# Second experts: the first layer for two batches per matmul, with the loop written out

### What does this kernel compute?

```python
def _L1_ffn_ref(hidden, router_w, router_b, sw1, sb1, sw2, sb2, rw1, rb1, rw2, rb2):
    D, H, E, TOP_K = 128, 256, 8, 2
    flat = hidden.reshape(T, d)
    router_probs = jax.nn.softmax(flat @ router_w + router_b, axis=-1)
    topk_probs, topk_idx = jax.lax.top_k(router_probs, TOP_K)
    weights = jnp.zeros_like(router_probs).at[jnp.arange(T)[:, None], topk_idx].add(topk_probs)
    sh = jax.nn.gelu(flat @ sw1 + sb1, approximate=False)
    shared_out = sh @ sw2 + sb2
    h1 = jax.nn.gelu(jnp.einsum('td,edh->teh', flat, rw1) + rb1[None], approximate=False)
    expert_out = jnp.einsum('teh,ehd->ted', h1, rw2) + rb2[None]
    mixed = jnp.einsum('ted,te->td', expert_out, weights)
    return (shared_out + mixed).reshape(b, s, d)
# in the caller, second block:
#   h = _layernorm(x) * (1 + cb) + sb
#   x = x + gb * _L1_ffn_ref(h, ...)
```

### Which lines change?

- The first layer works on q, a pair of batches: one matmul has 512 columns and makes one tile of 128 hidden units for both batches in one whole bank, so a set of weights is loaded once for two batches. Gelu works on 512 columns.
- The hidden layers of batches 0 and 1 (q = 0) now stand where batch 0 stood, those of batches 2 and 3 (q = 1) where batch 1 stood. Then come the four second layers of q = 0 in a row, then q = 2 and 3 with one second layer after tiles 2, 6, 10 and 14, and the last four second layers in a row.
- The loops over batches in this stage are written out on TensorE, ScalarE and VectorE; the copy `w9c` on GpSimd goes.
- For room, `hid` doubles, the split inputs `h4s` lie in `stack1`, `w9t` in `tabs`, some tiles move into narrower scopes, and the tables are split in `tabs` and `tabs1`, filled by two DMAs.

```diff
-        tabs = sb("tabs", [128, B, 6, C])
+        tabs = sb("tabs", [128, B, 4, C])
+        tabs1 = sb("tabs1", [128, B, 2, C])
...
-        hid = sb("hid", [128, 2, NF1, T])
+        hid = sb("hid", [128, 2, NF1, 2 * T])
...
-        w9t = sb("w9t", [E1 + 1, B * T])
-        w9c = sb("w9c", [E1 + 1, 2, T])
+        w9t = tabs[0:E1 + 1, :, :, :].rearrange("p b a c -> p (b a c)")[:, 0:B * T]
...
-        h4s = sb("h4s", [128, 2, 2, T], F32R)
+        h4s = stack1[:, :, :, :].rearrange("p g w t -> p (g w t)").rearrange("p (i x t) -> p i x t", i=2, x=2)
...
-                gp.dma_start(tabs[:, :, :, :].rearrange("p b a c -> p (b a c)"),
-                             rows_d.rearrange("b x -> (b x)").unsqueeze(0).broadcast_to([128, B * 6 * C])
-                             ).then_inc(s_tabs, 16)
+                for dst, lo, hi in ((tabs, 0, 4 * C), (tabs1, 4 * C, 6 * C)):
+                    gp.dma_start(dst[:, :, :, :].rearrange("p b a c -> p b (a c)"),
+                                 rows_d[:, lo:hi].unsqueeze(0).broadcast_to([128, B, hi - lo])).then_inc(s_tabs, 16)
...
-            gp.wait_ge(f_wtc, 4)
-            for i in range(2):
-                gp.tensor_copy(w9c[:, i, :], w9t[:, T * i:T * (i + 1)]).then_inc(f_wc, 1)
-            with gp.Fori(1, B // 2) as pair:
-                for i in range(2):
-                    b = 2 * pair + i
-                    gp.wait_ge(f_se, NT * (b - 1))
-                    hold(gp)
-                    gp.tensor_copy(w9c[:, i, :], w9t[:, ds(T * b, T)]).then_inc(f_wc, 1)
...
-            def gelus(c, i, f2):
-
-                n = 9 * c + f2
+            def gelu1(q, f):
+
+                n = NF1 * q + f
                 act.wait_ge(f_h, n + 1)
-                for k in range(2):
-                    f = 2 * f2 + k
-                    ins = nc.scalar.activation(hid[:, i, f, :], ps_b[(i + f2) % 2][:, k * T:(k + 1) * T], ACT.Gelu,
-                                               bias=wl("b1b", f, 1))
-                ins.then_inc(f_ge, 1)
+                if f == 0 and q >= 2:
+                    act.wait_ge(f_se, 2 * NT * (q - 1))
+                nc.scalar.activation(hid[:, q % 2, f, :], ps_b[n % 2][:, :], ACT.Gelu,
+                                     bias=wl("b1b", f, 1)).then_inc(f_ge, 1)
...
             def before_last1():
                 act.wait_ge(c_ev, 16 * B)
-                high1(0, 0)
-                high1(1, 1)
-                for f2 in range(NF1 // 2):
-                    gelus(0, 0, f2)
+                high1(0)
+                high1(1)
+                for f in range(NF1):
+                    gelu1(0, f)
...
-            with dve.Fori(0, B // 2 - 1) as pair:
-                for i in range(2):
-                    low1(2 * pair + i + 2, i)
-                    batch1(2 * pair + i, i)
-            for i in range(2):
-                batch1(B - 2 + i, i)
+            low1(2)
+            low1(3)
+            for c in range(B):
+                batch1(c, c % 2)
...
-            def hidden1(c, i, f2):
-                ge(pe, f_ge, 9 * c + f2 - 1)
-                if f2 == 0:
-                    pe.wait_ge(f_xl, c + 1)
-                for k in range(2):
-                    cols = slice((2 * f2 + k) * 128, (2 * f2 + k + 1) * 128)
-                    for wp, xp in ((0, 0), (0, 1), (1, 0)):
-                        ins = mm(ps_b[(i + f2) % 2][:, k * T:(k + 1) * T], w1s[:, wp, cols], h4s[:, i, xp, :],
-                                 start=(wp + xp == 0), stop=(wp == 1))
+            def hidden1(q, f):
+
+                n = NF1 * q + f
+                ge(pe, f_ge, n - 1)
+                if f == 0:
+                    pe.wait_ge(f_xl, q + 1)
+                cols = slice(f * 128, (f + 1) * 128)
+                for wp, xp in ((0, 0), (0, 1), (1, 0)):
+                    ins = mm(ps_b[n % 2][:, :], w1s[:, wp, cols], h4s[:, q % 2, xp, :],
+                             start=(wp + xp == 0), stop=(wp == 1))
                 ins.then_inc(f_h, 1)
...
-                pe.wait_ge(f_wc, c + 1)
-                mm(shared, w9c[:, i, t * 128:(t + 1) * 128], rb2_s[:, :], start=False, stop=True).then_inc(f_se, 1)
-
-            def chunk(c, i, last=False, ahead=True):
-                for f2 in range(NF1 // 2):
-                    if not last and ahead:
-                        hidden1(c + 1, 1 - i, f2)
-                    if f2 in (1, 5):
-                        second(c, i, f2 // 4)
-
-            chunk(0, 0, ahead=False)
-            chunk(1, 1)
-            with pe.Fori(1, B // 2 - 1) as pair:
-                for i in range(2):
-                    chunk(2 * pair + i, i)
-            chunk(B - 2, 0)
-            chunk(B - 1, 1, last=True)
+                mm(shared, w9t[:, c * T + t * 128:c * T + (t + 1) * 128], rb2_s[:, :], start=False,
+                   stop=True).then_inc(f_se, 1)
+
+            for t in range(2 * NT):
+                second(t // NT, t % NT)
+            for q in (2, 3):
+                for f in range(NF1):
+                    hidden1(q, f)
+                    if f in (2, 6, 10, 14):
+                        t = 2 * NT * (q - 1) + (f - 2) // 4
+                        second(t // NT, t % NT)
+            for t in range(NT * (B - 2), NT * B):
+                second(t // NT, t % NT)
```

More of the change, by code:

```diff
@@ L125, in build @@
         s_dum = sem("dummy_set")
-        spread = sb("spread", [128, 128 * F0], BF16)
         b2t = sb("b2t", [128, C])
@@ L153, in build @@
         new_scope()
+        tab8 = sb("tab8", [8, 6, C])
+        gate8 = sb("gate8", [8, 4, C])
+        gpos = sb("gpos", [8, 4, C])
+        gmax = sb("gmax", [8, 4, C])
+        gam8 = sb("gam8", [8, 4, C])
         stack = sb("stack", [128, SLOTS, 2, 2, T], F32R)
@@ L208, in build @@
         new_scope()
+        spread = sb("spread", [128, 128 * F0], BF16)
         h1 = sb("h1", [128, NF0, B * T])
@@ L295, in build @@
         f_h, f_ge = sem("hidden1"), sem("gelu1")
-        f_wc = sem("weights_batch")
         f_se = sem("second_layer")
@@ L549, in body @@
                     if isinstance(c, int) and c == 0:
-                        gp.wait_ge(s_tabs, 16)
+                        gp.wait_ge(s_tabs, 32)
                     gp.tensor_tensor(og[:, :, :], on[:, :, :], tabs[:, ds(c), 0, :].broadcast_to([128, NT, C]),
@@ L838, in body1, with high1 @@
                         nc.scalar.activation(o1t[:, :], ps_m[0][:, 0:T], ACT.Copy).then_inc(c_ots, 1)
-            def gelus(c, i, f2):
-                n = 9 * c + f2
+            def gelu1(q, f):
+                n = NF1 * q + f
                 act.wait_ge(f_h, n + 1)
-                for k in range(2):
-                    f = 2 * f2 + k
-                    ins = nc.scalar.activation(hid[:, i, f, :], ps_b[(i + f2) % 2][:, k * T:(k + 1) * T], ACT.Gelu,
-                                               bias=wl("b1b", f, 1))
-                ins.then_inc(f_ge, 1)
-            def high1(c, i):
-                nc.scalar.activation(h4s[:, i, 0, :], h2t[:, ds(T * c, T)], ACT.Copy).then_inc(f_xh, 1)
+                if f == 0 and q >= 2:
+                    act.wait_ge(f_se, 2 * NT * (q - 1))
+                nc.scalar.activation(hid[:, q % 2, f, :], ps_b[n % 2][:, :], ACT.Gelu,
+                                     bias=wl("b1b", f, 1)).then_inc(f_ge, 1)
+            def high1(q):
+                nc.scalar.activation(h4s[:, q % 2, 0, :], h2t[:, 2 * T * q:2 * T * (q + 1)],
+                                     ACT.Copy).then_inc(f_xh, 1)
             def before_last1():
                 act.wait_ge(c_ev, 16 * B)
-                high1(0, 0)
-                high1(1, 1)
-                for f2 in range(NF1 // 2):
-                    gelus(0, 0, f2)
+                high1(0)
+                high1(1)
+                for f in range(NF1):
+                    gelu1(0, f)
             act.wait_ge(s_h2, B)
@@ L872, in _ @@
             nc.scalar.activation(lg1[:, :, :], lg1[:, :, :], ACT.Exp).then_inc(f_exp, 1)
-            for f2 in range(NF1 // 2):
-                gelus(1, 1, f2)
+            for f in range(NF1):
+                gelu1(1, f)
             for i in range(4):
@@ L878, in _ @@
                                      ACT.Copy).then_inc(f_wtc, 1)
-            high1(2, 0)
-            high1(3, 1)
-            with act.Fori(1, B // 2 - 1) as pair:
-                for i in range(2):
-                    for f2 in range(NF1 // 2):
-                        gelus(2 * pair + i, i, f2)
-                    high1(2 * pair + i + 2, i)
-            for i in range(2):
-                for f2 in range(NF1 // 2):
-                    gelus(B - 2 + i, i, f2)
+            high1(2)
+            high1(3)
+            for q in (2, 3):
+                for f in range(NF1):
+                    gelu1(q, f)
         @block.vector
@@ L1162, in body1 @@
                         nc.vector.tensor_tensor(yg[:, :, :], ps_m[1][:, 0:T].rearrange("p (t c) -> p t c", t=NT),
```

(51 more changed lines are left out.)

### What did one profiled run look like?

The page is one execution under the profiler, slowest core; times in us unless marked ns, Lnnn a source line. Parts: engine busy times, 40 slices in busy tenths (PEclk is TensorE's granted clock), DMA queues, the critical chain, the costliest instruction groups (busy, mean ns, idle before and its releaser), DMA issues.

```text
span 759.7 us, 15838 instructions
## 1 busy us (share of the span) xinstructions
PE 652.3 (86%) x5340; PEld 430.5 (57%) x5340; DVE 523.2 (69%) x1259; ACT 477.0 (63%) x1055; POOL 312.8 (41%) x484
## 2 busy tenths in 40 slices
PE   5786988888898889786598999899899799999995
PEld 3333444444444435375465555565565588989985
DVE  3466799999999715756578888889888334444445
ACT  1015888888888865301287898898899663444331
POOL 2214255355354331037575777777778300000000
PEclk9857999999999996989688999999999889999999
DMA  7306132123223000000210210220120000000000
GB/s 310 86 3 234 28 88 70 47 69 80 58 49 91 4 2 0 1 0 1 56 46 12 56 42 20 53 54 21 41 56 2 1 1 1 15 8 8 7 8 14
DMA packets 17852, 33.07 MB, mean 44 GB/s; under 512 B 4506, under 2 KB 10819, under 8 KB 17268
## 3 DMA queue, kind: packets, MB, share of 16 engines
q1 hardware_dynamic: 17604, 28.97, 14.1%
q0 software_dynamic: 176, 3.17, 1.2%
HBM read 8.95 MB, written 1.07 MB: 13 GB/s over the span
## 4 chain that ended last, share of the span: by engine, by line
PE 50%; DVE 21%; ACT 13%; issue 10%; POOL 4%; DMA 1%; SPq 0%; ACTq 0%; DVEq 0%; POOLq 0%
PE bank L1637 9%; DVE negmax L952 8%; PE bank L1584 6%; PE bank L1320 5%; PE bank L1341 4%; PE bank L1512 4%; ACT prob L789 4%; PE bank L1367 3%; PE bank L1523 3%; PE bank L1423 2%; PE bank L1502 2%; ACT hid L846 2%; DVE negmax L1138 2%; DVE clip L1131 2%; PE bank L1291 2%
## 5 line engine op out<-in xcount | busy, mean ns | idle before, releaser
L952 DVE TENSOR_REDUCE negmax<-bank 128x2 f32<-128x512 f32 x256 | 164.0, 684 | 38.8 <-PE bank L1320 37.9
L671 ACT ACTIVATE probs<-bank 128x512 f32<-128x512 f32 x256 | 139.1, 596 | 41.6 <-PE bank L1327 39.2
L616 POOL TENSOR_TENSOR dec<-clip,w_late 128x512 f32<-128x512 f32 x128 | 139.2, 1093 | 49.0 <-DVE clip L1131 40.4
L789 ACT ACTIVATE prob<-dec,negmax 128x256 f32<-128x256 f32 x256 | 116.6, 510 | 16.4 <-DVE negmax L1138 15.4
L1131 DVE TENSOR_SCALAR clip<-bank 128x512 f32<-128x512 f32 x128 | 87.0, 680 | 30.9 <-PE bank L1502 29.0
L846 ACT ACTIVATE hid<-bank,w_late 128x256 f32<-128x256 f32 x144 | 57.9, 472 | 72.2 <-PE bank L1584 72.0
L1512 PE MATMUL bank<-w_early,prob 128*128 128x128 f32 x512 | 86.9, 294 | 14.7 <-ACT prob L789 14.2
L1320 PEld LDWEIGHTS bank<-stack 32*128 32x128 f32 x512 | 41.3, 192 | 82.2 <-DVE negmax L952 53.4
L1320 PE MATMUL bank<-stack 32*128 32x256 f32 x512 | 67.3, 338 | 22.7 <-DVE negmax L952 16.3
L1138 DVE TENSOR_REDUCE negmax<-dec 128x2 f32<-128x512 f32 x128 | 86.2, 674 | 0.0
L1341 PE MATMUL bank<-probs,v 128*32 128x256 f32 x1024 | 82.8, 396 | 3.3 <-ACT ot L677 3.2
(11 more groups left out here) (229 smaller groups left out, 964.9 us busy)
## 6 DMA issues: line engine op xcount, KB each, us to landing
stack<-hl SPq DMA_DIRECT2D x96, 128.0 KB
stack<-hl SPq DMA_DIRECT2D x128, 64.0 KB, 2.1
w_late<-in_late SPq DMA_DIRECT2D x1, 3379.0 KB, 14.6
tabs<-table_rows POOLq DMA_DIRECT2D x1, 3072.0 KB, 12.2
w_early<-in_early SPq DMA_DIRECT2D x1, 1160.0 KB, 5.2
x_all<-in_x SPq DMA_DIRECT2D x1, 1024.0 KB, 7.3
out<-x_all SPq DMA_DIRECT2D x8, 128.0 KB, 1.9
stack<-zeros SPq DMA_DIRECT2D x32, 16.0 KB
```

Source lines behind the costliest of these rows:

```text
L616: gp.tensor_tensor(dec[:, u % 4, :], clip[:, u % 2, :], wl("decay"), ALU.mult).then_inc(c_mul, 1)
L671: nc.scalar.activation(probs[:, r % 2, j, :], ps_t[n % 3][:, :], ACT.Exp, scale=SCALE0).then_inc(s_exp, 1)
L789: ins = nc.scalar.activation(prob1[:, h % 2, t * T:(t + 1) * T], dec[:, h % 4, t * T:(t + 1) * T], ACT.Exp, bias=negmax1[:, h % 4, t:t + 1])
L952: nc.vector.tensor_reduce(negmax[:, g, w, :, j], ps_s[n % 3][:, :].rearrange("p (t k) -> p t k", t=NT), AX.X, ALU.max, negate=True).then_i ...
```

### What were the times without the change?

| | |
|---|---|
| Time, median of 3 runs | 759.98 us (759.32 to 761.77) |
| Profiled execution: its time / its span | 761.29 us / 759.7 us |
| Mean granted TensorE clock | 0.936 of full speed |
| Busy: PE / PEld / DVE / ACT / POOL | 652.3 / 430.5 / 523.2 / 477.0 / 312.8 us |
| Line 1584, first layer: PE, 432 matmuls | 67.0 us busy |
| Line 1637, second layer: PE, 576 matmuls | 67.2 us busy |
| Line 846, Gelu on ScalarE, 144 instructions | 57.9 us busy |

### What happened to the run time?

The edit saved 0.72% of the run time.

The changed kernel takes 754.96 us (754.02 to 756.49, 4 runs) where the kernel before takes 759.73 us in the same series: ratio 0.9928, 95% interval 0.9906 to 0.995, so 4.8 us faster. The forecast of 748.6 us had the direction and more than twice the size (11.4 us against the first series' median of 759.98); the measured time lies at the upper edge of its range of 741 to 755 us.

A forecast was written before the change was run, and what follows sets the result against it. TensorE was taken to bound the kernel from 602 us on. The terms -22, +5.8, +5.8 and -1 gave net -11.4 us, so 748.6 us, with a range of 741 to 755.

The forecast's parts named there:

- TensorE bounds the last stage: Last stage, from 602 us to the end: TensorE alternates first and second layers almost without idle time; VectorE keeps pace.
- The gain of the wide matmul: First layer on TensorE: 512 columns about 220 ns against 284 for two before; 0.66 us a tile against 0.85 to 0.93.
- The pace of a tile: First layer standing alone: Gelu sets the pace, 0.66 + 0.60 + 0.25 in two banks, 0.76 us a tile; 0.71 between second layers.
- The rival that I named: First layer: 512 columns cost twice 256, hand-over exposed, low clock longer; tile 1.0 us, total 763 us; chance of slower 0.04.
- The 36 tiles between second layers: Tiles of q = 2 and 3: 25.6 us instead of 47.6 us for six batches, -22.
- a wait at the loop's end: Last stage: lost waits at the end of the loop go, -1 us.
- The tiles that moved: First layer ahead of the routing 9.93 to 15.7 us, +5.8; beside it 10.9 to 16.7, +5.8, low clock saving nothing there.
- The split table load has slack: Ahead of the last stage: the split table load, all that the change touches earlier, has slack.

### Why was the prediction right or wrong?

**The main cause of the measured gain.** The changed kernel is 4.8 us faster (759.73 to 754.96). 3.8 us of it are the last stage, and they are Gelu's: one of 512 columns takes 0.69 us where two of 256 took 0.84. With Gelu alone put back to 256 columns the last stage took 157.6 us (157.25 before, 153.4 with the change) and the kernel 759.39; with the matmuls alone put back the stage took 153.6 and the kernel, in the same series, 754.79. The rest lies ahead of the stage, where the split of the table load, alone in the kernel before, brought 760.38 to 757.96 us.

**The direction was right in part by luck.** The forecast drew most of its gain from wider matmuls, which brought nothing. What brought the gain was Gelu's width, which it had only as the pace of the tiles that stand alone, and the table load, which it had put at nothing.

**TensorE bounds the last stage: half right.** It was busy nearly all the time, but where the first layer stands alone what set the pace was a loop through two banks: a bank is filled, emptied by Gelu, and free again. With a third bank for those tiles the kernel took 749.67 us, on a chip where the kernel before took 762.02, and its last stage was 5.8 us shorter than the changed kernel's.

**The gain of the wide matmul: wrong, and the first step that failed.** I divided a merged row, 1.70 us for 12 matmuls, and took the 142 ns for what a matmul costs, weight load included. But such a row also holds the start of the first and the whole length of the last one. Six matmuls of 256 columns and three of 512, from narrow windows at full clock, are the honest pair (kernel before, then the changed one):

```profile
688.40 0.74 PE L1584 MATMUL bank<-h4s,w1s 128*128 128x256 f32 x4
688.40 0.98 PE L1584 MATMUL bank<-h4s,w1s 128*128 128x256 f32 x6
```
```profile
702.72 0.74 PE L1567 MATMUL bank<-stack,w1s 128*128 128x512 f32 x2
702.72 0.97 PE L1567 MATMUL bank<-stack,w1s 128*128 128x512 f32 x3
```

Two more matmuls of 256 columns add 0.24 us, one more of 512 adds 0.23. From six to the twelve of the merged row it is 1.70 - 0.98 = 0.72 us, again 120 ns each, so none of them waited; 0.26 us of the row are its start and end. Columns were the cost all along; the weight loads were hidden. The Trainium skill, page "TensorE: Matmul & The Clock Gate", section "Wait — 56ns, not 53.3ns?", puts start-to-start at the full clock at the columns over 2.4 GHz and about 2.5 ns more: 216 ns for 512 columns, and for 256, by estimate from it, 109 ns. The trace agrees that width brings nothing (2 x 109 against 216), and has both 6 to 10% longer, 120 and 230 to 235 ns, for these f32r matmuls.

**The pace of a tile: mechanism right, size wrong.** I gave the two-bank loop 0.66 + 0.60 + 0.25 us over two tiles, 0.76 a tile. In the changed kernel:

```profile
702.72 3.41 PE L1567 MATMUL bank<-stack,w1s 128*128 128x512 f32 x12
...
703.73 0.69 ACT L835 ACTIVATE hid<-bank,w_late 128x512 f32<-128x512 f32 x1 [4.65 <-PE bank L1567]
...
704.47 0.53 PEld L1567 LDWEIGHTS bank<-stack,w1s 128*128 128x128 f32 x3 [0.52 <-ACT hid L835]
...
705.96 4.18 PE L1622 MATMUL bank<-w_late,hid 128*128 128x128 f32 x36
```

From a tile's first matmul to the start of its Gelu 1.01 us (702.72 to 703.73), Gelu 0.69, back to the first weight load 0.05: 1.75 over two tiles, 0.875 a tile, as the Gelus show that start every 0.87 us. The kernel before had 1.02 (688.40 to 689.42), 0.84 and 0.06, 0.96 a tile. So only Gelu's term changed, and two banks halve what it saves. Against the forecast's 1.51 us the loop takes 1.75: Gelu 0.69 where I had 0.60, and matmuls with hand-over 1.06 where I had 0.91. The rival that I named, with 512 columns at twice the cost of 256 and the hand-over exposed in every tile, had these two conditions right; but the tile came every 0.875 us and not every 1.0. The 0.60 came from the Exp row of the page, a line with another function and no bias; the page of before had a 512-column Gelu with a bias, in the first experts, at a median of 687 ns. The Trainium skill, page "ScalarE: Activation LUTs", section "What ACT_TABLE_LOAD costs", gives an activation with a bias operand about 280 ns and 0.833 ns for each column. The trace has 472 and 687 ns for 256 and 512 columns, so 0.84 ns a column and 257 ns fixed: the slope agrees, the fixed part is a little less.

**The 36 tiles between second layers: -18.4 us instead of -22 and -1.** I had 25.6 us for them instead of 47.6, and a wait at the loop's end gone. Four tiles take 3.24 us (702.72 to 705.96), 0.81 each, where I had 0.71. The wait at the end that I counted as gone stayed (0.78 us instead of 0.93).

**The tiles that moved: +14.3 us instead of +11.6.** 9.93 us became 17.26 (forecast 15.7) and 11.2 became 18.2 (forecast 16.7). That they move, and that the low clock saves nothing on them, was right: the granted clock is at its low level, 1.2 GHz, for 4 to 7 us of each of the two pieces, before (mean 0.75 of full speed over 9.93 us and 0.70 over 11.2) and after (0.87 over 17.26 and 0.84 over 18.2). With the logits' +0.4 the stage gives -3.8 us where I had -11.4.

**"The split table load has slack": wrong.** The tables are needed late, but I asked only who waits for them. Their load holds up others. 3.17 MB went in 176 packets, 18 KB each on average, and TensorE was busy for 20.45 of the 28 us around the load (60 to 88 us); in 832 packets, with nothing else changed in the kernel before, it was busy for 22.40 of the same 28. Its standstill did not go, it came later and in parts: TensorE was busy for 0.09 of the 4 us from 68 to 72 us before, and for 0.76 of the 4 from 72 to 76 in the changed kernel. From 64 to 72 us, beside the large packets, the queue of the attention's stack loads moved 0.09 MB; beside the small ones it moved 0.63 MB in as long a time, 66 to 74 us. The Trainium skill, page "DMA: Bandwidth & Descriptors", section "Queues, rings and completion order", says that a DMA engine takes turns between its queues and changes only at a packet's end; by that rule large packets hold back the stack loads on the other queue, which the trace agrees with (0.09 against 0.63 MB). No run parts the size of the packets from the load's being two DMAs instead of one.

**Not a cause:** the new order and the written-out loops, taken together. With both widths put back to 256 columns the last stage took 157.8 us, 0.5 over before; whether one of them gains what the other loses was not tried. VectorE's tile does get shorter, from 5.0 to 4.0 us, off the path; the 4.03 us that I read for the kernel before hold only for its last tiles.

**What stays open.** In the profiles the load itself is worth 0.7 to 2 us. In the first experts (270 to 310 us), 1.5 to 2.8 us more separate the kernel before from every kernel with the split load; the clock's low stretches fall elsewhere there (granted clock 0.83 before, 0.91 with the split load alone). Whether the split moves them or chance does was not tried. The profiles differ by as much ahead of the load, in a part that the change does not touch: the first Exp of the attention starts at 53.5 us before and at 55.2 in the changed kernel, the last at 274.1 and 275.0, the last Gelu of the first experts at 306.7 and 305.3. So the split's 2.4 us rest on the medians of 12 and 20 runs; how much of them is the shorter standstill and how much the clock is not shown. The 3.8 us and the split's 2.4 also add up to more than the 4.8 and 4.2 us measured in the two series.

### What carries over to other kernels?

Read the cost of a matmul from the distance of two starts, not from a merged row, which holds its first one's start and its last one's whole length, and may hold a wait; where weight loads are hidden, wider matmuls save only what the engine that empties the bank saves. Write the loop through the banks as a sum (first matmul to the consumer's start, the consumer, the way back, over the number of banks), and take the consumer from a row with the same function and operands; a third bank, on top of the wide Gelu, brought 5.8 us of the stage here, where twice the width had brought 3.8. A large load with time to spare can still hold back smaller ones on the DMA engines that it shares, and so stop TensorE; here two DMAs with smaller packets cost less than one with large packets.

### What did the runs show of the hardware?

- f32r matmuls at full clock start 120 ns apart at 256 columns and 230 to 235 at 512, with or without a new weight load for each half.
- From the first of three 512-column matmuls to the start of the waiting Gelu 1.01 us pass, though the next tile's matmuls could start 0.70 us after the first: about 0.3 us of the hand-over is latency, which a third bank hid (one tile every 0.69 us).
- 512-column Gelus in a row start 0.69 us apart, their full length; two 256-column ones in a row start 0.37 apart, at 0.47 each (0.84 for the pair).
- The same 3.17 MB in two DMAs of 832 packets instead of one of 176 made the kernel 2.4 us faster (760.38 to 757.96), though the two landed after 11.0 and 13.6 us and the single one after 12.2.
